# Order of the FFN tail: two batches at a time on TensorE and VectorE

### What does this kernel compute?

```python
def reference(x, W, b, gamma, beta, fc1_w, fc1_b, fc2_w, fc2_b):
    h = tok(x, W, b, gamma, beta)          # (8, 746, 128)
    h = h + attn(layernorm(h))
    return h + ffn(layernorm(h), fc1_w, fc1_b, fc2_w, fc2_b)

def attn(x):
    w = softmax(einsum('btk,bsk->bts', x, x), axis=2)
    return einsum('bts,bsk->btk', w, x)

def ffn(x, fc1_w, fc1_b, fc2_w, fc2_b):
    ll, lh, hl, hh = haar_dwt2(x)
    ll_up = interp_linear_last(ll, 128)
    h = gelu(einsum('bfc,hc->bfh', ll_up, fc1_w) + fc1_b)     # 512 hidden
    ll_new = einsum('bfh,oh->bfo', h, fc2_w) + fc2_b
    return haar_idwt2(ll_new, lh, hl, hh)
```

### What was edited?

On TensorE the two projections of a pair, and the two change transposes of a pair, stand next to each other, and the transposes of the last band stand behind the projections of the third pair and ahead of the first products of batch 6. The projection of batch 6 stands behind the transposes of batch 5. On VectorE the bias sums and the finishes stand in pairs as well; the bias sum of batch 6 stays between the finishes of batches 4 and 5. No operation, size or wait is added or dropped.

```diff
--- before.py
+++ after.py
@@ -685,26 +685,26 @@
 
 
             project(0, 0)
+            project(1, 1)
             hidden(2)
-            project(1, 1)
             transpose_change(0, 0)
+            transpose_change(1, 1)
             hidden(3)
             project(2, 0)
-            transpose_change(1, 1)
+            project(3, 1)
             hidden(4)
-            project(3, 1)
             transpose_change(2, 0)
+            transpose_change(3, 1)
             hidden(5)
             project(4, 0)
-            transpose_change(3, 1)
-            hidden(6)
+            project(5, 1)
             pe.wait_ge(change_ok, 4)
             transpose_ll(B - 1, ll_last_ps)
-            project(5, 1)
+            hidden(6)
             transpose_change(4, 0)
-            project(6, 0)
             pe.wait_ge(ll_last_ok, 1)
             transpose_change(5, 1)
+            project(6, 0)
             hidden(7)
             transpose_change(6, 0)
             project(7, 1)
@@ -1219,21 +1219,21 @@
 
             add_attention(B - 1, 1)
             band_change(0, 0)
+            band_change(1, 1)
             second_moments(B - 1)
+            finish(0, 0)
             second_offsets(B - 1)
-            band_change(1, 1)
-            finish(0, 0)
+            finish(1, 1)
             band_change(2, 0)
-            finish(1, 1)
+            band_change(3, 1)
             band(B - 1)
             residual(B - 1)
-            band_change(3, 1)
             finish(2, 0)
+            finish(3, 1)
             band_change(4, 0)
-            finish(3, 1)
+            band_change(5, 1)
             dve.wait_ge(ll_tr, B + 1)
             nc.vector.tensor_copy(ll_t[:, B - 1, :], ll_last_ps).then_inc(ll_last_ok, 1)
-            band_change(5, 1)
             finish(4, 0)
             band_change(6, 0)
             finish(5, 1)
```

### What did one profiled run look like?

How to read it: one execution, slowest core, us unless ns; L and a number is a source line. 1 busy time by engine, 2 the same in 40 slices (tenths; PEclk the granted TensorE clock), 3 DMA queues, 4 the chain that set the end, 5 groups by cost and what they waited for, 6 DMA issues and landing times.

```text
span 202.6 us, 4063 instructions
## 1 busy us (share of the span) xinstructions
PE 193.7 (96%) x1354; PEld 159.4 (79%) x1354; DVE 130.4 (64%) x462; ACT 119.9 (59%) x216; POOL 42.8 (21%) x63
## 2 busy tenths in 40 slices
PE   7899999998899999999799999999999999999991
PEld 3899999994369969879669879789689699756651
DVE  1454444437636487999996787796836624569893
ACT  3454433335776676797299295493591798279430
POOL 2000000001412356274542622340100200020000
PEclk9999999999999999999999999999999999999999
DMA  5563530000000520708335034003005000004336
GB/s 149 124 150 70 121 70 7 0 0 2 2 3 0 115 40 3 144 14 81 78 78 81 0 78 79 0 0 78 2 16 65 0 2 3 0 0 151 127 124 206
DMA packets 34216, 11.46 MB, mean 57 GB/s; under 512 B 27128, under 2 KB 34136, under 8 KB 34200
## 3 DMA queue, kind: packets, MB, share of 16 engines
q1 hardware_dynamic: 33510, 10.61, 25.2%
q10 hardware_dynamic: 690, 0.65, 1.0%
HBM read 3.48 MB, written 3.06 MB: 32 GB/s over the span
## 4 chain that ended last, share of the span: by engine, by line
PE 71%; DVE 13%; POOL 4%; issue 4%; ACT 3%; DMA 3%; SPq 1%; DVEq 1%; POOLq 0%; ACTq 0%
PE bank L588 20%; PE bank L456 17%; PE bank L572 5%; PE bank L571 5%; PE bank L573 5%; PE bank L620 4%; PE bank L409 3%; PE bank L607 2%; DVE z L1059 2%; PE bank L608 2%; POOL h_halves L371 2%; DMA ht_halves<-h_halves 1%; DMA zt<-z_split 1%; POOL ln_rstd L397 1%; PE bank L426 1%
## 5 line engine op out<-in xcount | busy, mean ns | idle before, releaser
L588 PE MATMUL bank<-z,e 128*128 128x129 f32 (+1 forms) x576 | 68.1, 276 | 0.0
L588 PEld LDWEIGHTS bank<-z,e 128*128 128x128 f32 (+1 forms) x576 | 66.7, 190 | 0.9
L795 ACT ACTIVATE e<-bank,shift_c 128x746 f32<-128x746 f32 x48 | 42.4, 882 | 29.1 <-PE bank L573 26.8
L571 PE MATMUL bank<-zt 128*128 128x373 f16 x94 | 30.3, 322 | 1.3 <-DMA zt<-z_split 1.3
L572 PE MATMUL bank<-zt 128*128 128x373 f16 x96 | 30.9, 322 | 0.1
L573 PE MATMUL bank<-zt 128*128 128x373 f16 x96 | 30.9, 322 | 0.0
L847 ACT ACTIVATE g<-bank,fc_bias 128x374 f32<-128x374 f32 x32 | 15.7, 574 | 10.9 <-PE bank L608 10.9
L745 ACT ACTIVATE y<-bank,bias_c 128x373 f32 (+1 forms) x16 | 9.1, 572 | 20.1 <-PE bank L456 20.1
L391 POOL TENSOR_TENSOR ln_rstd<-ln_var,minus_half 128x6 f32<-128x6 f32 x8 | 10.9, 1358 | 43.8 <-DVE ln_mean L1022 43.8
L923 DVE BATCH_NORM_STATS2 bn<-y (+1 forms) x16 | 8.8, 548 | 17.1 <-ACT y L745 17.1
L810 ACT ACTIVATE n<-h,ln_off,ln_rstd 128x128 f32<-128x128 f32 x48 | 19.2, 482 | 0.0
(11 more groups left out here) (144 smaller groups left out, 308.7 us busy)
## 6 DMA issues: line engine op xcount, KB each, us to landing
out<-r SPq DMA_DIRECT2D x7, 256.0 KB
xin<-in_x SPq DMA_DIRECT2D x8, 160.0 KB
out<-r SPq DMA_DIRECT2D x7, 117.0 KB
xin<-in_x SPq DMA_DIRECT2D x8, 74.4 KB
xin<-in_x SPq DMA_DIRECT2D x16, 32.0 KB
fc_rows<-in_L_ffn_fc_w SPq DMA_DIRECT2D x1, 256.0 KB, 3.2
out<-r ACTq DMA_DIRECT2D x1, 256.0 KB
xin<-in_x SPq DMA_DIRECT2D x8, 29.2 KB
```

The lines of the kernel that those rows point to most:

```text
L571: nc.tensor.matmul(dst, w_hi_z, zt[:, par, 0, 0:NP], start=True, stop=False)
L588: last = nc.tensor.matmul(o_ps[:, par, j * (C + 1):(j + 1) * (C + 1)], e[0:rows, k, tile_cols(i):tile_cols(i) + P], z[zu][0:rows, k, :], s ...
L795: nc.scalar.activation(e[:, i, 0:T].rearrange("p (a n) -> p a n", a=2), s_bufs[i % 3 if b >= 2 else i % 2], ACT.Exp, bias=shift_c[:, :]).t ...
```

### What were the times without the change?

| what | value |
|---|---|
| median of 3 runs | 204.66 us (204.17 to 205.22) |
| profiled execution, own time | 204.47 us |
| profiled execution, span | 202.6 us |
| TensorE products, busy | 193.7 us (96%) |
| VectorE busy | 130.4 us (64%) |
| ScalarE busy | 119.9 us (59%) |
| chain that ended last, share of PE / DVE | 71% / 13% |

### What did the forecast say?

The prediction took TensorE to bind the tail behind the last attention, its sum unchanged, and the later seventh batch to move the end by +0.2 us. It forecast 204.8 us, range 204.1 to 205.5.

### What happened to the run time?

New time over old: 0.9967, so close to no change.

The kernel with the change took 204.19 us against 205.01 us before (medians of 22 runs each): ratio 0.9967, 95% interval 0.9957 to 0.9977. By the ratio that is a gain of about 0.68 us; the medians lie 0.82 us apart. One execution of the kernel before took 399.79 us, and the ratio leaves it out.

A forecast was written before the change was run, and what follows sets the result against it.

The forecast's parts named there:

- TensorE binds the tail: Behind the last attention TensorE's stretches follow without a gap, four transposes or products at a time; a second projection takes 1.41 us.
- The same products, so the new order can't shorten TensorE's sum: In the tail, products, transposes, sums and activations stay the same; the order can only open a wait or move the last links.
- fewer changes between kinds of product: On TensorE, these may give back some of the +0.2 us; no size given.
- No new wait on TensorE: Both bias sums of a pair precede its transposes; each GELU has a first product or two transposes' time ahead of its projection.
- The second normalisation: At 181.29 for 2.42 us, it slides about half a microsecond; VectorE takes that up ahead of the transposed last band.
- The seventh batch's second products end 0.48 us later: Behind the sixth's change transposes they end near 194.2 instead of 193.69; the last bias sum comes at 197.8, +0.2 us in all.
- The chain behind it: On VectorE, the seventh's bias sum and two finishes run back to back into the last bias sum: 3.60 us.
- The strongest way to a slower end: Second normalisation over a microsecond late behind the fourth batch's GELU, TensorE waiting at paired transposes: about 206.0 us; slower 0.12.

### Why was the prediction wrong on the direction, and what the gain is?

The main cause: in the tail TensorE's time from the first projection to the last fell from 21.78 to 20.95 us, without a product less, because in the order of pairs it changes six times fewer (8 instead of 14) between products of 64 weight columns, the second products (the projections), and products of 128 columns, the first products and the transposes. By these 0.83 us a change costs 0.14 us on average. Two runs show that it is this and not any change of product: with the transposes taken apart again and only the projections left together, the stretch stayed at 20.96 us and the time at 0.9961 of before (0.9948 to 0.9974); and with the projection's weights widened to 128 columns, the extra 0.25 us that two projections on their own cost against a double one was gone, and so was the extra 0.09 us ahead of a projection (0.17 us from the first product ahead of it, in place of 0.26 us). Widening also made the projection's products run one at a time in place of two at a time, so whether the width itself or the running in twos makes the change cost something stays open.

The Trainium skill, in TensorEngine Tiling (Array Packing), section Key Properties, states that "Changing tiling mode (not just tile) drains the TensorE". The trace agrees: 0.14 us for each change here, and none once all products had the same columns. That what TensorE does in this time is a drain is the page's word; the runs show only the cost and where it falls.

Point by point:

- TensorE binds the tail: right. It had no gap in either trace until the last projection, and most of its saving passed to the end (0.70 of 0.83 us). Its stretches are three transposes and eight products each, not four as was said; no number hangs on that.
- The same products, so the new order can't shorten TensorE's sum: this is the step that failed. The sum of the products was taken for the time of the sequence. The prediction named fewer changes between kinds of product as something that might give some of it back and put no number on it; it was 0.83 us, four times the loss that was forecast.
- No new wait on TensorE: right. Both bias sums of a pair and the copy of the last band came in time; TensorE's only named wait stayed the one of 0.6 us (0.5 us before) at the very end. The second normalisation did slide by half a microsecond in the profile, from 181.29 to 181.83 us, though against the tail's start it hardly moved (7.20 and 7.23 us).
- The seventh batch's second products end 0.48 us later, behind the sixth's transposes, so the end moves by +0.2 us: the exchange is real, but it was laid on a clock of before. All six dropped changes lie ahead of these products; counted from the first projection they began at 17.68 instead of 18.19 us, 0.51 us earlier in spite of the exchange. Their bias sum followed 0.16 us closer (1.53 instead of 1.69 us behind their start), as VectorE was no longer at the fifth batch's finish then. The chain behind it has the length that was forecast: 197.38 - 193.81 = 3.57 us, against 3.60 us. So the last bias sum came 0.70 us earlier, and the runs show 0.68 us (0.33%).
- The strongest way to a slower end, a late second normalisation and late bias sums that hold TensorE: not in this change. A milder form came when half of it was made. With VectorE in the new order and TensorE in the old one, the second bias sum waited 1.51 us, the second moments behind it with it, and the time rose by 0.35% (0.18 to 0.53%).

The forecast of 204.8 us, with no change as the likeliest outcome, lay close to the 204.19 us measured, but the direction was the other one. That the time fell inside the stated range of 204.1 to 205.5 us is owed to the range and not to the mechanism.

Not all of the change earns the gain. With the first two pairs alone the kernel took 0.9970 of before (0.9954 to 0.9986), the stretch 21.24 us with ten changes: 0.54 us for four changes, 0.135 us each. With only the third pair and what follows it, the ratio was 1.0001 (0.9988 to 1.0015). There the seventh's projection stands behind one more set of transposes, which takes back what the two dropped changes give, and the arrangement had a wait of about 0.3 us of its own, so what the third pair is worth alone stays open.

Also tested and refuted: that the second half of one projection overlaps the first of the next where they meet. With the pieces of every other projection exchanged, so that the same half met, two projections still took 2.67 us.

### What carries over to other kernels?

Where TensorE is the limit, count in the program how often it changes between products with different numbers of weight columns, and price a change from the trace: the spacing from a group's start to the next group's start, alone and where two of the group follow each other (here 1.41 and 2.67 us), and the step into the group against the spacing of the products ahead of it (here 0.26 and 0.17 us). An order that groups them shortens TensorE with the same work. Look at the engine in the chain with it too: VectorE in the new order with TensorE in the old one cost 0.35%. The reverse, TensorE's new order alone, was not run. Count such stretches from an event that the change doesn't touch, here the first projection, as the start of the tail lay anywhere from 173.8 to 174.8 us in kernels with the same code ahead of it.

### What did the runs show of the hardware?

- Changes between 64 and 128 weight columns cost about 0.14 us each, in 32-bit products of 374 columns with transposes of 128 columns beside them; changes between first products and transposes, all with 128 weight columns, cost nothing that added up (20.96 against 20.95 us with two more of them).
- A projection more in a row costs 2.67 - 1.41 = 1.26 us with 64 columns (pieces alternating between two halves of the partitions) and 5.21 - 2.69 = 2.52 us with 128 columns: twice as much. In the traces the narrow products start in twos, under 0.01 us apart, every 0.31 us, and the wide ones one at a time, every 0.31 us.
